# A fused last step in a layer norm, and softmax attention with its sums and context two groups behind and its normalisation deferred

## The diff under test

In the layer norm of the second layer (`with_s` false) the last multiplication writes `xn` itself, where before it wrote a float buffer that a copy then converted. In the attention, the sums and the context of a group stand behind the scores two groups later (`grp >= 2`, `pgrp = grp - 2`), where before they stood behind the scores one group later; `pt2` still has two slots. The last two groups of a window are then taken together at its end. The spreading of the reciprocals, the ACT copies and the final multiplication are put off to group 2 of the next window (`emit_norm`), and the context alternates between two halves of banks 6 and 7 from window to window.

```diff
-            VN(lambda v, a=xfrot[sq_sl]: v.tensor_tensor(a[:], a[:], bcB[:], OP.mult))
-            VD()
-            cvx = VI(lambda v, a=xfrot[sq_sl], c=c: v.tensor_copy(xn[:, c, :], a[:]))
+            if with_s:
...
+            else:
+                cvx = VI(lambda v, a=xfrot[sq_sl], c=c: v.tensor_tensor(
+                    xn[:, c, :], a[:], bcB[:], OP.mult))
...
+        def emit_norm():
+            pp, gg, par, rc = pend[0]
+            pend[0] = None
+            b0, b1 = (6, 7) if par == 0 else (7, 6)
+            wt("t", cv, rc)
+            TI(lambda t: t.matmul(psB[4][:, :], onesr_f[:], sqrot[1][0:1, 0:512],
+                                  start=True, stop=True))
+            t_b1 = TI(lambda t: t.matmul(psB[5][:, :], onesr_f[:],
+                                         sqrot[1][0:1, 512:1024], start=True, stop=True))
+            wt("s", ct, t_b1)
+            SN(lambda s: s.copy(recipb_s[0:64, :], psB[4][0:64, :]))
+            s_rb = SI(lambda s: s.copy(recipb_s[64:128, :], psB[5][64:128, :]))
+            sc2_ev["rb"] = s_rb
+            wt("v", cs, s_rb)
...
             for g in range(NTG):
+                par = (p * NTG + g) % 2
                 for grp in range(8):
                     ptsl = grp % 2
                     wt("t", cs, sc2_ev.get("s", 0))
...
-                    if grp > 0:
-                        pgrp = grp - 1
-                        if grp == 1:
-                            wt("t", cv, aev.get("ctx", 0))
+                    if grp >= 2:
+                        pgrp = grp - 2
+                        psl = pgrp % 2
+                        if grp == 2:
+                            if pend[0] is not None:
+                                emit_norm()
                             wt("t", cs, sc2_ev.get("rb", 0))
+                            wt("t", cv, aev.get(("ctx", par), 0))
...
-                        pt2_mm[1 - ptsl] = ct.n
+                        emit_ctx(pgrp, psl, par)
+                        pt2_mm[psl] = ct.n
                     wt("s", ct, t_sc)
                     wt("s", ct, pt2_mm.get(ptsl, 0))
                     SN(lambda s, ptsl=ptsl: s.activation(
...
-                wt("t", cv, cv_rc)
-                t_b0 = TI(lambda t: t.matmul(psB[4][:, :], onesr_f[:],
...
-                sc2_ev["s"] = s_rb
...
+                pend[0] = (p, g, par, cv_rc)
+        if pend[0] is not None:
+            emit_norm()
```

More of the change, by code:

```diff
@@ L293, in emit_ln @@
             VD()
-            VN(lambda v, a=xfrot[sq_sl]: v.tensor_tensor(a[:], a[:], bcB[:], OP.mult))
-            VD()
-            cvx = VI(lambda v, a=xfrot[sq_sl], c=c: v.tensor_copy(xn[:, c, :], a[:]))
+            if with_s:
+                VN(lambda v, a=xfrot[sq_sl]: v.tensor_tensor(a[:], a[:], bcB[:], OP.mult))
+                VD()
+                cvx = VI(lambda v, a=xfrot[sq_sl], c=c: v.tensor_copy(xn[:, c, :], a[:]))
+            else:
+                cvx = VI(lambda v, a=xfrot[sq_sl], c=c: v.tensor_tensor(
+                    xn[:, c, :], a[:], bcB[:], OP.mult))
             if with_s:
@@ L1150, in build_program, with emit_ctx @@
         pt2_mm = {}
+        pend = [None]
+        def emit_ctx(pgrp, psl, par):
+            b0, b1 = (6, 7) if par == 0 else (7, 6)
+            for h in range(2):
+                for tkk in range(2):
+                    tk = 2 * pgrp + tkk
+                    off = (2 * h + tkk) * 512
+                    last = (h == 1 and tkk == 1)
+                    emitter = TI if last else TN
+                    if h == 0:
+                        emitter(lambda t, tk=tk, psl=psl, off=off, b=b0: t.matmul(
+                            psB[b][0:64, :], v_p2[:, tk, 0:64],
+                            pt2[:, psl, off:off + 512],
+                            start=(tk == 0), stop=(tk == NTT - 1),
+                            tile_position=(0, 0), skip_group_check=True))
+                    else:
+                        emitter(lambda t, tk=tk, psl=psl, off=off, b=b1: t.matmul(
+                            psB[b][64:128, :], v_p2[:, tk, 64:128],
+                            pt2[:, psl, off:off + 512],
+                            start=(tk == 0), stop=(tk == NTT - 1),
+                            tile_position=(0, 64), skip_group_check=True))
+        def emit_norm():
+            pp, gg, par, rc = pend[0]
+            pend[0] = None
+            b0, b1 = (6, 7) if par == 0 else (7, 6)
+            wt("t", cv, rc)
[8 more added lines that the diff above has]
+            wt("v", cs, s_rb)
+            VN(lambda v, pp=pp, gg=gg, b=b0: v.tensor_tensor(
+                smix[0:64, pp, gg * 512:(gg + 1) * 512], psB[b][0:64, :],
+                recipb_s[0:64, :], OP.mult))
+            aev[("ctx", par)] = VI(lambda v, pp=pp, gg=gg, b=b1: v.tensor_tensor(
+                smix[64:128, pp, gg * 512:(gg + 1) * 512], psB[b][64:128, :],
+                recipb_s[64:128, :], OP.mult))
         for p in range(8):
@@ L1263, in build_program @@
                                 off = (2 * h + tkk) * 512
-                                TN(lambda t, tk=tk, psl=1 - ptsl, off=off, h=h: t.matmul(
+                                TN(lambda t, tk=tk, psl=psl, off=off, h=h: t.matmul(
                                     psB[4 + h][0:1, 0:512], onesc_bf[:],
@@ L1293, in build_program @@
                         bias=col["tmpa"][:, 5:6], scale=0.125))
-                ptsl = 7 % 2
                 wt("t", cs, sc2_ev["s"])
[L1296 to L1320, removed]
@@ L1321, in build_program @@
-                t_ctx = TI(lambda t: t.nop()) if False else ct.n
-                pt2_mm[ptsl] = ct.n
+                for pgrp in (6, 7):
+                    psl = pgrp % 2
+                    for h in range(2):
+                        for tkk in range(2):
+                            tk = 2 * pgrp + tkk
+                            off = (2 * h + tkk) * 512
+                            TN(lambda t, tk=tk, psl=psl, off=off, h=h: t.matmul(
+                                psB[4 + h][0:1, 0:512], onesc_bf[:],
+                                pt2[:, psl, off:off + 512],
+                                start=(tk == 0), stop=(tk == NTT - 1)))
@@ L1323, in build_program @@
+                for pgrp in (6, 7):
+                    emit_ctx(pgrp, pgrp % 2, par)
+                t_ctx = ct.n
+                pt2_mm[0] = pt2_mm[1] = t_ctx
                 wt("s", ct, t_ctx)
```

## The computation

```python
xn = _layernorm(x, axis=-1)
...
scores = jnp.einsum('bhqd,bhkd->bhqk', q, k) / np.sqrt(hd).astype(np.float32)
probs = jax.nn.softmax(scores, axis=-1)
ctx = jnp.einsum('bhqk,bhkd->bhqd', probs, v)
...
x = x + s * g
```

## Baseline

| what | value |
|---|---|
| median of two runs | 7376.95 us (7192.68 and 7561.23) |
| the profiled execution's own time | 7183.44 us |
| its span on the slowest core | 7181.9 us |
| spans of the eight cores | 7170.7 to 7181.9 us |
| mean granted TensorE clock, all cores | 0.823 to 0.825 |
| PE busy / ACT busy / DVE busy | 5274.0 / 1709.2 / 1197.1 us |
| windows of the second attention (reciprocals, L1327) | 32, first at 3105.2, last at 4677.9 us |
| reciprocal L1327 | 32 times, 6541 ns each |
| PE's wait for it (L1329) | 254.1 us in 32 times |

### Its profile

How to read it: one execution, slowest core, us unless ns; L and a number is a source line. 1 busy time by engine, 2 the same in 40 slices (tenths; PEclk the granted TensorE clock), 3 DMA queues, 4 the chain that set the end, 5 groups by cost and what they waited for, 6 DMA issues and landing times.

```text
span 7181.9 us, 60729 instructions; the slowest of 8 cores (7170.7 to 7181.9 us)
## 1 busy us (share of the span) xinstructions
PE 5274.0 (73%) x23776; PEld 2076.0 (29%) x24088; DVE 1197.1 (17%) x1761; ACT 1709.2 (24%) x1897; POOL 360.7 (5%) x679
## 2 busy tenths in 40 slices
PE   6666655666567764256665665689999999999999
PEld 3222222111222221012221221134444444444444
DVE  4200111004111124522222222210010001001000
ACT  0244333550101110043333334410011011001101
POOL 0000000000100000000000000020011001001100
PEclk7655555557889997577777787899999999999999
DMA  3000000000553432400000000088889889889987
GB/s 107 6 6 6 6 6 6 1 1 12 107 133 109 110 99 100 140 0 0 1 1 0 1 0 0 0 141 158 151 160 159 151 155 164 153 151 161 159 150 143
DMA packets 153481, 560.01 MB, mean 78 GB/s; under 512 B 16754, under 2 KB 21106, under 8 KB 112244
## 3 DMA queue, kind: packets, MB, share of 16 engines
q0 software_dynamic: 99920, 417.38, 34.0%
q1 hardware_dynamic: 53284, 138.72, 6.0%
HBM read 927.24 MB, written 33.55 MB: 134 GB/s over the span
## 4 chain that ended last, share of the span: by engine, by line
PE 62%; ACT 16%; DVE 8%; DMA 7%; issue 5%; DVEq 1%; ACTq 0%; SPq 0%; POOL 0%; POOLq 0%
PE pb L1420 12%; PE pb L1438 12%; ACT pt L602 7%; PE psA L578 4%; ACT pt L1288 3%; ACT pt L1291 3%; PE pb L1456 3%; DVE sqrot L1327 3%; PE psA L1393 3%; PE psA L1398 3%; PE psA L1250 3%; PE psA L543 2%; PE psA L869 2%; PE psA L1162 2%; DMA w1hb<-w1hS 1%
## 5 line engine op out<-in xcount | busy, mean ns | idle before, releaser
L1420 PE MATMUL pb<-hA,wHb 128*128 128x512 bf16 x4014 | 883.7, 380 | 12.2 <-DVE hA L1407 7.9
L1438 PE MATMUL pb<-hB,wHb 128*128 128x512 bf16 x4014 | 880.4, 379 | 8.8 <-ACT hB L1426 4.5
L602 ACT ACTIVATE pt<-psA 128x2048 bf16<-128x2048 f32 x256 | 480.5, 1877 | 454.9 <-PE psA L578 454.9
L1420 PEld LDWEIGHTS pb<-hA,wHb 128*128 128x128 bf16 x4096 | 401.4, 98 | 494.6 <-issue 14.4
L1438 PEld LDWEIGHTS pb<-hB,wHb 128*128 128x128 bf16 x4096 | 400.5, 98 | 488.7 <-issue 6.3
L578 PE MATMUL psA<-q_p,k_p 64*128 64x512 bf16 x1024 | 259.6, 599 | 304.8 <-ACT pt L602 297.7
L1250 PE MATMUL psA<-q_p,k_p 64*128 64x512 bf16 x1024 | 194.8, 459 | 267.6 <-ACT pt L1291 229.4
L1327 DVE RECIPROCAL sqrot<-sqrot 1x1024 f32<-1x1024 f32 x32 | 209.3, 6541 | 910.6 <-ACT sqrot L1325 910.6
L869 PE MATMUL psA<-xng,w1hb 128*128 128x512 bf16 x1004 | 260.0, 407 | 136.4 <-DMA w1hb<-w1ht 55.5
L1469 DVE TENSOR_TENSOR sg<-gt,smix 128x512 f32<-128x512 bf16 x32 | 22.2, 693 | 1966.0 <-ACT gt L1463 1954.9
L1288 ACT ACTIVATE pt<-psA,col_tmpa 128x1024 bf16<-128x1024 f32 x256 | 285.0, 1113 | 271.7 <-PE psA L1250 271.6
(11 more groups left out here) (321 smaller groups left out, 5120.4 us busy)
## 6 DMA issues: line engine op xcount, KB each, us to landing
wHb<-h1wt POOLq DMA_DIRECT2D x128, 1024.0 KB, 9.2
wHb<-h2wt POOLq DMA_DIRECT2D x128, 1024.0 KB, 8.5
w12b<-w1wt POOLq DMA_DIRECT2D x128, 256.0 KB, 5.4
w12b<-w2wt POOLq DMA_DIRECT2D x128, 256.0 KB, 6.3
wHb<-w3wt POOLq DMA_DIRECT2D x32, 1024.0 KB, 9.8
w1hb<-w1hS SPq DMA_DIRECT2D x96, 256.0 KB, 2.6
w2hb<-w2hS SPq DMA_DIRECT2D x48, 512.0 KB, 3.4
xrot<-xT SPq DMA_DIRECT2D x16, 1024.0 KB, 5.4
```

What stands on the lines that cost most here:

```text
L602: sc_ev["s"] = SI(lambda s, ptsl=ptsl: s.activation(pt[:, ptsl, :], psALL[:, :, :], AF.Silu))
L1420: emitter(lambda t, it=it, slh=slh, bank=bank: t.matmul(psB[bank][:, :], wslH[slh][:, it, :], hA[:, it, :], start=(it == 0), stop=(it == 31)))
L1438: emitter(lambda t, it=it, slh=slh, bank=bank: t.matmul(psB[bank][:, :], wslH[slh][:, it, :], hB[:, it, :], start=(it == 0), stop=(it == 31)))
```

## Timing with the edit

Run time went up by 5.3%.

| | before | after |
|---|---|---|
| ratio, with its 95% interval | 1 | 1.0533 (1.0516 to 1.055) |
| lowest time | 7181.92 us | 7565.21 us |
| median of all executions | 7324.56 us (10) | 7958.04 us (11) |
| span of the profiled execution | 7181.9 us | 7575.3 us |
| cores of the profiled executions, median of cores 0 to 3 | 7177.6 us | 7552.9 us |

The change made the kernel 5.3% slower: 393 us by the two profiled spans. From the first to the last of the 32 reciprocals, the second attention took 4677.9 - 3105.2 = 1572.7 us before and 5074.1 - 3108.8 = 1965.3 us after.

What follows compares the result with a forecast made beforehand. The second attention was taken as bound by a loop between PE and ACT. Windows up to 13.5 us longer, times 32, gave 430 us, taken as 340, onto the profiled 7183 us: 7520 us predicted, range 7230 to 7680.

Steps and rivals of the forecast that it cites:

- Way of the change: Whole kernel: slower by over 2% at chance 0.75, within 2% at 0.18, faster by over 2% at 0.07.
- The serial chain: Second attention, from group 2: exponentials wait for scores, sums and context; period near 4.5 us, 6.2 at low clock, not 3.0.
- What the deferral gives back: Second attention, window's end: reciprocal hides behind groups 0 and 1, spreading and copies return in group 2; about 7 us saved.
- The clock: Second attention: PE busy 47%, so mostly the low clock expected, as the first attention, PE 60% busy, was granted 0.59.
- the allowance of 90 us: Second attention: 430 us added taken as 340, for some groups at full clock and projections no longer starting cold.
- The strongest way to no slowdown: Second attention: clock stays full without the 8 us idle stretch at window ends; window 40 to 42 us, time about 7180 us.

## Afterwards

### Why the prediction was right in its mechanism and short in its size

The main cause: with two slots in `pt2` and a lag of two groups, every exponential from group 2 on has to wait until the context two groups back has been read out of the slot that it will overwrite, and that context stands on PE behind the scores that the exponential itself needs. ACT's wait in front of the exponentials went from 271.7 to 726.6 us, 691.4 of them for the context. With a third slot in `pt2` and nothing else altered the wait for the context is gone and the kernel takes 0.9706 of the time before (0.9483 to 0.9929), where two slots took 1.0533.

- **Way of the change: right.** Slower was forecast at 0.75, and it is 5.3% slower. The forecast of 7520 us is 45 to 60 us below the executions that the ratio rests on (7565 to 7580 us), whose times lie in its range of 7230 to 7680 us; the median of all executions, 7958.04 us, does not.
- **The serial chain: right.** The periods of 4.5 us at full and 6.2 us at low clock, worked out from rows of before, were measured as 4.50 us (with unneeded matmuls put in PE's waits, so that the clock was near full) and 6.20 us (in the changed kernel). Most groups of the changed kernel lay between the two, 5.8 us in the mean.
- **What the deferral gives back: nearly right, but not between pairs.** About 7 us a window were forecast. With the third slot, which takes the wait for the context away and leaves the rest of the change, a window within a pair takes 34.4 us in the mean in place of 40.5: 6.1 us. From the last reciprocal of a pair to the first of the next it is 84.1 us in place of 85.8: only 1.7 us. With two slots, the lag put back to one group and the deferral kept, cores 0 to 3 took 7033.2 us in place of 7177.6.
- **The clock: right.** The forecast was that an emptier PE would mostly get the low clock, as in the first attention (0.59). A window of the changed kernel was granted 0.61, one of before 0.79. With matmuls of no use put where PE waits, a window was granted 0.92 and cores 0 to 3 took 7270 us in place of 7553: 283 us go with the clock, and 265 us (7270 against 7005 with the third slot) with the chain near full clock. Against these 548 us in all stand about 173 us (7177.6 to 7004.7) that the rest of the change gains. The difference, 375 us, is the loss on these cores. The forecast went by likeness to another stretch; beyond the rise when PE's waits were filled, no run here shows what sets the level.
- **The step that failed** is the allowance of 90 us. It took the added time from 430 us (32 windows, each 13.5 us longer at the low clock) down to 340 us, for groups at full clock and for projections that no longer start cold. From the first to the last reciprocal the loss is 392.6 us, where 31 windows at 13.5 us would be 418.5: of the 90 us only 26 were there. The groups gave some: within a pair a window took 48 to 54 us, 52.1 in the mean, which is 11.6 us longer and not 13.5, some 46 us over 24 windows. The projections gave nothing. Each of the seven stretches that holds them took 102.2 us in the mean in place of 85.8, which is 16.4 us longer, 2.9 above the 13.5. PE starts the projections at once now, but after 16 matmuls (3.61 us) it waits 3.8 us for DVE, which must end the reciprocal before it can empty the banks, and the next 16 take 6.15 us; the kernel before took about as long for both (9.59 us) without the wait. DVE's rows, then PE's (L1210 is the projection):

```profile
3267.60 6.54 DVE L1349 RECIPROCAL sqrot<-sqrot 1x1024 f32<-1x1024 f32 x1 [39.80 <-ACT sqrot L1347]
3274.17 1.53 DVE L1217 TENSOR_SCALAR q_p<-psA,scC_q,vcol 128x512 bf16<-128x512 f32 x2
```

```profile
3275.13 6.15 PE L1210 MATMUL psA<-xn,wqi_q 128*128 128x512 bf16 x16 [3.77 <-DVE q_p L1217]
```

- **Left out of the sum** are the last two groups of a window, which are now taken together behind the last exponential. ACT's wait for them, in front of its copies of the sums, was 58.4 us in the 32 windows before and 154.4 us after (99.8 us with the third slot). Before, then after:

```profile
  PE pb L1316: 58.4, 32
```

```profile
  PE pb L1172: 154.4, 32
```

- **Also left out** is the spread between executions: the sum starts at the profiled 7183 us, and not at the median of all executions, and nothing in it reaches the 7958.04 us.
- **The strongest way to no slowdown that was named** said that the clock would stay full, since PE's rest of 8 us at each window's end is gone, and that the time would then be about 7180 us. The rest is gone (0.57 us for the reciprocal in place of 7.9), and the clock was low all the same. And near full clock, in the run with the matmuls of no use, the time is about 7270 us and not 7180: the window shown took 42.05 us (42.6 in the mean within a pair), at the upper end of the 40 to 42 us that were given for it.

The gap in front of every exponential is also how the trace shows a missing buffer. The Trainium skill, "Perfetto Trace Analysis", section "Identifying Performance Opportunities", under "Optimization Strategy", says that the same gap repeating over a stretch on the engine that should be saturated can mean that there isn't enough memory for the next tile. The trace agrees: from a window's third group on, ACT's gap in front of the exponentials came with every group (4.09 us at the low clock, 2.37 us near the full one), and with the third slot it is 0.91 us, the wait for the scores.

### What to carry to other kernels

When a consumer is put one step later in a software pipeline, the buffer between needs one slot more; with as many slots as steps of lag, the producer waits for the consumer that was just queued behind its own input, and the two engines take turns. Before such a change, write out for one step which instruction frees the slot and where it stands in its engine's queue. And price the lost overlap at both clocks: here a chain that makes PE wait cost once by itself (265 us near full clock) and once more by the clock that PE was then granted (283 us).

### What the runs showed of the hardware

More work made the changed kernel faster: 1536 matmuls that nobody reads, 419.3 us of busy time, took 283 us off (7552.9 to 7270.0 us on cores 0 to 3). They lay in PE's waits, and the granted clock in a window rose from 0.61 to 0.92.

In the changed kernel the clock went back and forth inside one window. Timeline of its core 0, scores and sums of two groups that follow each other:

```profile
3709.20 0.61 PE L1299 MATMUL psA<-q_p,k_p 64*128 64x512 bf16 x4 [2.38 <-ACT pt L1327]
3709.74 1.86 PE L1316 MATMUL pb<-pt,onesc_bf 128*1 128x512 bf16 x4
...
3714.98 0.61 PE L1299 MATMUL psA<-q_p,k_p 64*128 64x512 bf16 x4 [2.37 <-ACT pt L1327]
3715.52 1.02 PE L1316 MATMUL pb<-pt,onesc_bf 128*1 128x512 bf16 x4
```

The same work, four row sums, took 1.86 us in one group and 1.02 us in the next, each behind scores at 2.4 GHz (0.61 us) and a wait of 2.4 us; in the first the clock fell to 1.2 GHz between the scores and the sums. The Trainium skill, "TensorE: Matmul & The Clock Gate", section "A second HAM failure mode: psum-queue depth-cycling", tells of a kernel whose short rests between groups of matmuls let the clock swing between half and full rate. This trace agrees, with rests of 2.4 us in front of the scores of both groups.
